# Weight preparation and the first tiles in another order, in a layer of two spectral FFNs and a causal product on eight cores

### What does this kernel compute?

```python
# x: (8, 4096, 1024); wq: (1024, 1024); wf = w_freq_real + i * w_freq_imag: (1024, 1024)
def ffn(x):   # fft, product with wf, real part of the inverse fft
    return jnp.real(jnp.fft.ifft(jnp.einsum('bnd,do->bno', jnp.fft.fft(x), wf))) + bias
def attn(x):  # 16 heads of 64; no softmax
    q = (x @ wq) by heads; k = v = x by heads
    return jnp.tril(q @ k.T) @ v
x = x + 0.5 * ffn(layernorm(x))
x = x + attn(layernorm(x))
x = x + 0.5 * ffn(layernorm(x))
```

### What was edited?

- The exchanged row is loaded into a buffer of its own (wrow), at the start, and ScalarE copies it into the block in two halves. The sums and differences of block 0 are made in halves. The sums of block 3 move ahead of four uY operations.
- FFN 1 of tiles 0 and 1 (four units, the fourth in a bank of ps_P) is summed in three K steps: blocks 0, 4, 1, 5, then 2, 6, then 3, 7. Before, three units were summed in two steps (0, 4, 1, 5, 2, 6, then 3, 7), and the fourth came after.
- ScalarE makes the squares of the query weights' norm later, second(2) ahead of the norm of tile 2, second(3) ahead of that of tile 3, and the query weights and roots in another order.
- The planes (norm, high part, rest) of tiles 2 and 3 for the query product are made earlier in the first turn, on VectorE, ScalarE and GpSimd.
- The mean and variance of tiles 6 and 7 come from ScalarE (a Copy and a Square with accum_out over 1024 elements) and GpSimd, in place of bn_stats and bn_aggr on VectorE.

```diff
 block.tensor
-            for g, h in ((0, 0), (0, 1), (1, 0)):
+            pe.wait_ge(m_mx, 4)
+            pe.wait_ge(m_my, 4)
+            for g in range(2):
                 pe.wait_ge(m_t[1, g], 16)
-                pe.wait_ge(m_mx, 6)
-                pe.wait_ge(m_my, 6)
-                pe_ffn_part(pe, g, h, (0, 4, 1, 5, 2, 6), True, False)
+                for h in range(2):
+                    pe_ffn_part(pe, g, h, (0, 4, 1, 5), True, False)
+            pe.wait_ge(m_mx, 6)
+            pe.wait_ge(m_my, 6)
+            for g in range(2):
+                for h in range(2):
+                    pe_ffn_part(pe, g, h, (2, 6), False, False)
             pe.wait_ge(m_mx, 8)
             pe.wait_ge(m_my, 8)
-            for g, h in ((0, 0), (0, 1), (1, 0)):
-                pe_ffn_part(pe, g, h, (3, 7), False, True)
-            pe_ffn(pe, 1, 1, 1)
+            for g in range(2):
+                for h in range(2):
+                    pe_ffn_part(pe, g, h, (3, 7), False, True)
...
 block.scalar
-            se.wait_ge(m_fs, 2)
-            se.dma_start(wst[0][0:1, :], d_wf[512:513, :]).then_inc(m_drow, 16)
+            se.dma_start(wrow[0:1, :], d_wf[512:513, :]).then_inc(m_drow, 16)
+            se.wait_ge(m_drow, 16)
+            for n in range(2):
+                se.wait_ge(m_fs, n + 1)
+                se.copy(wst[0][0:1, 2048 * n:2048 * (n + 1)],
+                        wrow[0:1, 2048 * n:2048 * (n + 1)]).then_inc(m_row, 1)
...
+            for i in range(8, 16):
+                sc_first(se, i)
             for j in range(1, 4):
                 sc_square(se, 0, j)
-            for i in range(8, 16):
-                sc_first(se, i)
...
-            sc_square(se, 1, 0)
             sc_ffn_weight(se, 0)
-            sc_square(se, 1, 1)
-            sc_square(se, 1, 2)
             sc_second(se, 1)
-            sc_square(se, 1, 3)
+            for j in range(4):
+                sc_square(se, 1, j)
             sc_ffn_weight(se, 1)
+            sc_second(se, 2)
             sc_norm(se, 1, 2)
             sc_planes(se, 1, 2)
-            sc_second(se, 2)
             sc_ffn_weight(se, 2)
+            sc_second(se, 3)
             sc_norm(se, 1, 3)
-            sc_second(se, 3)
             sc_planes(se, 1, 3)
...
-            for i in range(4):
+            for i in range(8):
                 sc_query_weight(se, 0, i)
             sc_planes(se, 2, 0)
-            for i in range(4, 8):
-                sc_query_weight(se, 0, i)
+            for i in range(2):
+                sc_query_weight(se, 1, i)
+            sc_planes(se, 2, 1)
+            for i in range(2, 6):
+                sc_query_weight(se, 1, i)
             sc_root(se, 0, 0)
-            sc_planes(se, 2, 1)
+            for i in range(6, 8):
+                sc_query_weight(se, 1, i)
             sc_root(se, 0, 1)
-            for i in range(8):
-                sc_query_weight(se, 1, i)
+            sc_root(se, 1, 0)
...
+                if P == 0:
+                    sc_sum(se, a6)
+                    sc_sum(se, b6)
+                    sc_sum_squares(se, a6)
+                    sc_sum_squares(se, b6)
                 if P < NP - 3:
                     sc_norm(se, 1, a6)
...
 block.vector
-            ve_sums(ve, 0, ((0, 1), (1, 2)))
+            ve_sums(ve, 0, 0, 1)
             ve_cosines(ve, 0, 0)
+            ve_differences(ve, 0, 0, 1)
+            ve_sums(ve, 0, 1, 2)
             ve_sines(ve, 0, 0)
+            ve_differences(ve, 0, 1, 2)
+            ve_cosines(ve, 0, 1)
             ve_spectrum(ve, 0, 0)
-            ve_differences(ve, 0)
-            ve_cosines(ve, 0, 1)
             ve_sines(ve, 0, 1)
...
-            ve_ffn(ve, 1, 0, 0)
-            ve_bn(ve, 2, 0, 0)
-            ve_ffn(ve, 1, 0, 1)
-            ve_bn(ve, 2, 0, 1)
-            ve_aggr(ve, 2, 0)
             ve_rest(ve, 1, 3)
-            ve_ffn(ve, 1, 1, 0)
-            ve_bn(ve, 2, 1, 0)
+            for g in range(2):
+                for h in range(2):
+                    ve_ffn(ve, 1, g, h)
+                    ve_bn(ve, 2, g, h)
+                ve_aggr(ve, 2, g)
             ve_norm(ve, 2, 0)
...
 in the first turn of the main loop (P == 0)
+                    ve_bn(ve, 2, a2, 0)
+                    ve_bn(ve, 2, a2, 1)
                     ve_rest(ve, 1, 4)
+                    ve_aggr(ve, 2, a2)
+                    ve_bn(ve, 2, b2, 0)
+                    ve_bn(ve, 2, b2, 1)
                     ve_rest(ve, 1, 5)
+                    ve_aggr(ve, 2, b2)
...
-                if P < NP - 3:
+                if 0 < P < NP - 3:
                     ve_bn(ve, 1, a6, 0)
                     ve_bn(ve, 1, a6, 1)
                     ve_aggr(ve, 1, a6)
```

More of the change, by code:

```diff
@@ L88, in build_program @@
         m_drow = sem("m_drow")
+        m_row = sem("m_row")
         m_tu = sem("m_tu")
@@ L126, in build_program @@
         m_nr = sem("m_nr")
+        m_as = sem("m_as")
+        m_nm6 = sem("m_nm6")
+        m_aq = sem("m_aq")
+        m_var = sem("m_var")
         m_rs = {k: sem("m_rs%d" % k) for k in (1, 2, 3)}
@@ L158, in build_program @@
               for k in (1, 2, 3)}
+        asum = E0(nc.sbuf_tensor("asum", [128, 2], F32))
+        asq = E0(nc.sbuf_tensor("asq", [128, 2], F32))
+        negm = E0(nc.sbuf_tensor("negm", [128, 2], F32))
         nmr = [E0(nc.sbuf_tensor("nmr%d" % j, [128, 1], F32)) for j in range(2)]
@@ L200, in build_program @@
         sc, sbias, R2, R3 = tensors(S0, ["sc", "sbias", "R2", "R3"], 1024, F32)
+        with contextlib.ExitStack() as S1:
+            wrow, = tensors(S1, ["wrow"], 4096, F32)
         with contextlib.ExitStack() as S1:
@@ L365, in _, with mv_count @@
             sy.wait_ge(m_dbias, 16)
+        def mv_count(k, g):
+            return g - 1 if k == 1 and g >= 8 else g + 1
         def gp_scales(gp, m, undo):
@@ L383, in gp_rstd @@
         def gp_rstd(gp, k, g):
-            gp.wait_ge(m_mv[k], g + 1)
+            gp.wait_ge(m_mv[k], mv_count(k, g))
             if g >= 2:
@@ L395, in gp_rstd, with gp_negmean, gp_rstd_sums @@
                                  op1=ALU.mult).then_inc(m_nr, 1)
+        def gp_negmean(gp, g):
+            c = g - 6
+            gp.wait_ge(m_as, c + 1)
+            gp.tensor_scalar(negm[:, c:c + 1], asum[:, c:c + 1], -1.0 / D, None,
+                             op0=ALU.mult).then_inc(m_nm6, 1)
+        def gp_rstd_sums(gp, g):
+            c = g - 6
+            gp.wait_ge(m_aq, c + 1)
+            gp.wait_ge(m_n[1], g - 1)
+            r2 = rstd[1][g % 2]
+            gp.tensor_scalar(r2[:, 0:1], asq[:, c:c + 1], 1.0 / D, EPS, op0=ALU.mult,
+                             op1=ALU.add).then_inc(m_var, 1)
+            gp.wait_ge(m_var, c + 1)
+            gp.tensor_tensor(r2[:, 1:2], r2[:, 0:1], sexp[:, 0:1], op=ALU.pow).then_inc(m_rs[1], 1)
+            gp.wait_ge(m_rs[1], g + 1)
+            gp.wait_ge(m_nm6, c + 1)
+            gp.tensor_tensor(nmr[g % 2][:, :], negm[:, c:c + 1], r2[:, 1:2],
+                             op=ALU.mult).then_inc(m_nr, 1)
         def gp_bias(gp, k, g):
@@ L437, in _ @@
                 gp.memset(st[j][:, :].bitcast(F32), 0.0).then_inc(m_sz, 1)
+            gp.wait_ge(m_pv[1], 4)
+            gp_bias(gp, 1, 3)
             gp_rstd(gp, 2, 0)
             gp_rstd(gp, 2, 1)
-            gp_bias(gp, 1, 3)
             gp_rstd(gp, 1, 4)
@@ L446, in _ @@
                 a6, b6 = 2 * P + 6, 2 * P + 7
-                if P < NP - 2:
+                if P == 0:
+                    gp_rstd(gp, 2, a2)
                     gp.wait_ge(m_pv[1], b4 + 1)
                     gp_bias(gp, 1, a4)
-                    if P:
-                        gp.wait_ge(m_pv[3], bm + 1)
+                    gp_rstd(gp, 2, b2)
+                    gp.wait_ge(m_sb, s_index(b, 0) + 1)
+                    gp_bias(gp, 1, b4)
+                elif P < NP - 2:
+                    gp.wait_ge(m_pv[1], b4 + 1)
+                    gp_bias(gp, 1, a4)
+                    gp.wait_ge(m_pv[3], bm + 1)
                     gp_bias(gp, 1, b4)
@@ L455, in _ @@
                     gp_bias(gp, 3, am)
-                gp_rstd(gp, 2, a2)
-                gp_rstd(gp, 2, b2)
+                    gp_rstd(gp, 2, a2)
+                    gp_rstd(gp, 2, b2)
                 if P:
@@ L460, in _ @@
                     gp_bias(gp, 3, bm)
-                if P < NP - 3:
+                if P == 0:
+                    gp_negmean(gp, a6)
+                    gp_negmean(gp, b6)
+                    gp_rstd_sums(gp, a6)
+                    gp_rstd_sums(gp, b6)
+                elif P < NP - 3:
                     gp_rstd(gp, 1, a6)
@@ L484, in pe_bank @@
                     pe.wait_ge(m_e[x], 2 * y + z + 1)
-            return ps_D[n % 3]
+            return unit_bank(item)
         def pe_ffn(pe, k, g, h):
@@ L529, in pe_scores @@
                 pe.wait_ge(m_ma, i)
+            else:
+                pe.wait_ge(m_e[1], 4)
             for v, q in ((0, qX), (1, qY)):
@@ L728, in sc_norm @@
```

(99 more changed lines are left out.)

20 lines of the change are left out of this document (10 added, 10 removed).

### Where does the old version spend its time?

The page is one execution under the profiler, slowest core; times in us unless marked ns, Lnnn a source line. Parts: engine busy times, 40 slices in busy tenths (PEclk is TensorE's granted clock), DMA queues, the critical chain, the costliest instruction groups (busy, mean ns, idle before and its releaser), DMA issues.

```text
span 953.3 us, 21294 instructions; the slowest of 8 cores (934.0 to 953.3 us)
## 1 busy us (share of the span) xinstructions
PE 890.5 (93%) x7892; PEld 566.6 (59%) x7892; DVE 754.1 (79%) x985; ACT 349.9 (37%) x411; POOL 279.3 (29%) x326
## 2 busy tenths in 40 slices
PE   0789779899999999999999999999999999999887
PEld 0567336565664757575757575666666665657653
DVE  4878778978586787979797969697979787858783
ACT  3656536252332334342424243433333333313220
POOL 0224422051231324142423232323323232302121
PEclk9989798878888999999999999999999999999999
DMA  8864636342434738373737464555454545232432
GB/s 257 272 171 105 170 67 139 85 89 45 106 73 89 134 67 156 67 155 46 166 57 138 86 136 84 126 88 123 90 121 97 117 91 125 53 89 46 116 62 89
DMA packets 213942, 104.74 MB, mean 110 GB/s; under 512 B 201169, under 2 KB 201297, under 8 KB 212817
## 3 DMA queue, kind: packets, MB, share of 16 engines
q1 hardware_dynamic: 213840, 103.37, 49.4%
q10 hardware_dynamic: 2, 0.02, 0.0%
HBM read 36.26 MB, written 16.78 MB: 56 GB/s over the span
## 4 chain that ended last, share of the span: by engine, by line
PE 77%; DVE 9%; issue 5%; DMA 3%; ACT 3%; POOL 2%; DVEq 0%; ACTq 0%; SPq 0%; POOLq 0%
PE ps_D L493 42%; PE ps_D L520 22%; PE ps_P L537 4%; PE ps_O L581 3%; PE ps_O L570 3%; PE ps_S L552 2%; DMA wst<-wf 2%; PE ps_D L503 1%; DVE bnst L964 1%; PE ps_all L605 1%; PE ps_all L607 1%; DVE R L995 1%; DMA R<-x 1%; DVE fold L1045 1%; ACT nb L729 1%
## 5 line engine op out<-in xcount | busy, mean ns | idle before, releaser
L493 PE MATMUL ps_D<-wMX,pT 128*128 128x512 f16 x1000 | 245.8, 390 | 3.0 <-DMA pT<-tk 2.1
L493 PE MATMUL ps_D<-wMY,pT 128*128 128x512 f16 x1000 | 244.2, 388 | 0.0
L400 POOL TENSOR_TENSOR R<-R,sbias 128x1024 f32<-128x1024 f32 x64 | 156.5, 2447 | 279.7 <-DVE sp L1019 135.7
L493 PEld LDWEIGHTS ps_D<-wMY,pT 128*128 128x128 f16 x1000 | 99.7, 100 | 124.2 <-issue 25.5
L493 PEld LDWEIGHTS ps_D<-wMX,pT 128*128 128x128 f16 x1000 | 93.5, 100 | 114.1 <-issue 25.7
L520 PE MATMUL ps_D<-qT,wQX 128*128 128x256 f16 x1024 | 139.4, 281 | 11.4 <-ACT wQX L846 6.6
L520 PE MATMUL ps_D<-qT,wQY 128*128 128x256 f16 x1024 | 138.8, 281 | 0.0
L964 DVE BATCH_NORM_STATS2 bnst<-R 128x6 f32<-128x512 f32 x192 | 123.9, 679 | 3.6 <-DMA R<-x 0.5
L995 DVE SCALAR_TENSOR_TENSOR R<-ps_D,scal,R 128x512 f32<-128x512 f32 x128 | 94.8, 741 | 36.9 <-PE ps_D L493 34.1
L761 ACT ACTIVATE sp<-sc 128x1024 f16<-128x1024 f32 x64 | 67.7, 1057 | 147.0 <-DVE sc L1011 147.0
L988 DVE SCALAR_TENSOR_TENSOR tk<-tk,nb 128x1024 f16<-128x1024 f16 x64 | 80.0, 1250 | 49.0 <-ACT tk L744 49.0
(11 more groups left out here) (87 smaller groups left out, 897.2 us busy)
## 6 DMA issues: line engine op xcount, KB each, us to landing
R<-x SPq DMA_DIRECT2D x32, 512.0 KB, 6.5
out<-R SPq DMA_DIRECT2D x31, 512.0 KB, 2.9
wst<-wf SPq DMA_DIRECT2D x8, 1024.0 KB, 20.4
wqA<-wq SPq DMA_DIRECT2D x12, 512.0 KB, 8.1
tst<-tab SPq DMA_DIRECT2D x2, 1024.0 KB, 17.8
wqB<-wq SPq DMA_DIRECT2D x4, 512.0 KB, 6.3
pT<-tk SPq DMA_TRANSPOSE x64, 4.4
sbias<-bias SPq DMA_DIRECT2D x1, 512.0 KB, 14.7
```

The source lines that it names most:

```text
L400: gp.tensor_tensor(r[:, :], r[:, :], sbias[:, :], op=ALU.add).then_inc(m_b[k], 1)
L493: last = pe.matmul(out[:, :], t[:, 1024 * v + 128 * kb:1024 * v + 128 * kb + 128], w[:, 1024 * kb + 512 * h:1024 * kb + 512 * (h + 1)], st ...
```

### How long did it take before?

| | us |
|---|---|
| median of 3 runs | 954.35 (953.81 to 954.9) |
| the profiled execution's own time | 954.7 |
| its span, core 5, the slowest | 953.3 |
| span of cores 0 to 4 | 951.1 to 952.9 |
| span of cores 6 and 7 | 934.0 and 935.1 |
| PE busy, core 5 | 890.5 (93%) |
| VectorE busy | 754.1 (79%) |
| ScalarE busy | 349.9 (37%) |
| GpSimd busy | 279.3 (29%) |

### What did the forecast say?

The prediction took PE to bound the main loop, so only its idle time before about 200 us could be won. Its terms, 7 - 3 + 1 + 3 + 2 = 10 us, gave 944 us, range 935 to 951.

### Faster or slower?

Run time went down by 4.3%.

| | us |
|---|---|
| before, median of 4 executions | 954.08 (953.21 to 954.9) |
| changed, median of 4 executions | 913.41 (912.71 to 913.73) |
| ratio, 95% interval | 0.957 (0.955 to 0.959) |
| changed, profiled execution and its span (core 2) | 912.71, 911.3 |
| spans of the eight cores, changed | 907.0 to 911.3 |

The kernel became 40.7 us faster. The forecast was 944 us, 935 to 951.

A forecast was written before the change was run, and what follows sets the result against it.

The forecast's parts named there:

- 7 us of the hole filled: PE's 7.1 us wait at 98 to 106 us for wMY of the third step: 7 us of it counted as filled.
- The new order removes idle time of VectorE but little work, so here 3 us are given back: At the waits for the query weights' roots, PE arriving earlier would wait longer: 3 of the 7 us lost again.
- the roots' own order wins 1: At the 6.6 us of waits for the query weights' roots, the changed order of the roots gains 1 us.
- At 180 to 200 us PE is idle 4 us: 3 us: PE idle behind the norm of tile 6: four bn_stats leaving VectorE and earlier statistics on ScalarE gain 3 us.
- VectorE runs ahead by about 2 us at the start: At the start, the copied row and the halves let VectorE run ahead, a gain of about 2 us.
- The clock as the way to the other side: Denser work drops the clock from 110 us on; 50 us more at 0.81 cost 10 us, ending at 957; slower: chance 0.11.

### Why was the prediction wrong?

**Direction right, size wrong; the main cause.** The kernel took 913.4 us where 944 was forecast. Of the 40.7 us of the first comparison, 25 belong to the change: with no core held at a granted clock of 0.81 it took the slowest core from 938.5 to 913.2 us (0.973, 0.971 to 0.975). A typical core, the median over cores that were not held there, went from 934.9 to 909.4. The change won them by other orders of the lists, with some work moved from VectorE to ScalarE, up to turn 1 of the main loop: VectorE stood idle 26.4 in place of 45.1 us up to turn 1's second state product, and did 5.3 us less work there (one core that kept its clock). That VectorE, rather than TensorE, set the pace there is argued from three measurements. TensorE's own order of the K blocks was worth 1.3 us. Filling its holes with matmuls of no use won nothing (typical core 935.4 beside 935.2 us). And in the first turn a core at a mean clock of 0.79 lost only 1.4 us of 49.6 to one at 0.89. The other 15 us of the first comparison are a stretch at 0.81. The kernel before had it on six cores of the profiled execution, and its other times, 953 to 955 us, say the same; the changed kernel had it on none of that visit.

**"7 us of the hole filled", of which 3 are given back.** The prediction took TensorE's wait for the third weight step, 7.1 us, as the largest gain, net 4, and saw two ways to it: four units that start with the K blocks already there, and squares taken from ahead of a copy on ScalarE. With TensorE's order of the K blocks alone put back, the typical core lost 1.3 us and the slowest nothing measurable: the first FFN units started 6 us later and the first query unit only 2.6. With ScalarE's order put back, which is squares behind the copies of the first product and norms behind the second copies, the typical core lost 5.0 us, and the first FFN units started 3.5 to 5.5 us later. The two together are 6.3 us, near the 7 by size, but the larger part came from ScalarE's order and not from filling the hole, and the run does not part the squares from the norms.

**"The new order removes idle time of VectorE but little work, so here 3 us are given back, and the roots' own order wins 1".** This is the step that failed most, a net loss of 2 us where 8.1 us were won. With the lists of query weights, planes and FFN adds put back alone, the typical core lost 8.1 us and TensorE's wait for the roots of the query weights came back at 6.6 us. The prediction had taken VectorE as nearly full there, 8.74 of 10 us, but that row is the stretch from 100 to 110 us, ahead of the FFN units. Where TensorE waited for the roots, from 130 to 150 us, VectorE had room on the same core:

```profile
130.00:140.00 10.00, 7.24 (x62) 3.26 (x60) 7.60 (x9) 2.86 (x2) 1.79 (x1) 1.00 0.40 77
140.00:150.00 10.00, 7.60 (x56) 6.26 (x57) 7.91 (x13) 9.92 (x13) 0.00 (x0) 0.83 0.31 74
```

The third of the busy times is VectorE's, 7.60 and 7.91 of 10 us. From the first FFN unit to the first query unit, on a core that kept its clock, VectorE was busy 27.82 of 35.5 us before and 32.70 of 34.9 after: 5.5 of its 7.7 idle us there could be filled with work. That this work stood in the way later is read from the next stages, 4.5 and 5.7 us shorter, and not from a run of its own.

**"At 180 to 200 us PE is idle 4 us: 3 us".** With the first turn put back alone, 8.0 us were lost. On a core that was not held, the stage from the first to the second state product of turn 1 took 15.2 us with the turn put back and 9.5 in the changed kernel: 3.8 us less idle, near the term, and 1.9 us less of the same matmuls, as the mean clock was 1.00 in place of 0.79. The prediction priced the hole by its idle time and put the clock behind it at nothing. A further 2.9 us were lost ahead of that stage, where the prediction saw no hole. Nor was the 4 us a good reading: it is a fixed window on the slowest core. A core that was not held had 7.3 us idle in the same window, 180 to 200 us; by stage, from one state product to the next, the two had 4.5 and 5.4 us.

**"VectorE runs ahead by about 2 us at the start".** 3.4 us with the start alone put back; the right way.

**The sum.** The terms were 7 for the weight steps, a net loss of 2 at the query, 3 for the first turn and 2 for the start, 10 us. Measured by putting back they are 6.3, 8.1, 8.0 and 3.4, 25.8 us. So 10 of the missing 15 are the query lists and 5 the first turn.

**The clock as the way to the other side.** The prediction let the stretch at 0.81 come earlier and last longer, and end at 957 us. It took the stretch for granted in the kernel before, although two of the eight cores did not have it and were done in 934 and 935 us. That was a second term of up to 17 us of which the sum had nothing, and that it fell on the side of the gain was luck. Filling three holes of the kernel before with matmuls of no use made no fewer pairs fall (7 of 24 executions with a pair held down, the kernel before 4 of 34 beside them), and the changed kernel itself fell in 3 of 5 executions on one visit, when the kernel before did in 1 of 17. What decides when it comes is still open, and so is whether the change makes it rarer or more frequent: on another visit the kernel before had it in 7 of 7 executions, and the changed kernel with one part put back in 11 of 21. That the first comparison had it on one side alone is not shown to be the change's doing.

### What carries over to other kernels?

When all engines have holes in a stage, look for the engine with the least of them and see what its list waits for; here VectorE had 45 us of idle time up to turn 1 against TensorE's 55, and the orders of work around it were worth 3 to 8 us each, while closing TensorE's largest hole by its own order alone was worth 1 us of 7. Read such holes by stage, from one product to the next, and on a core that is not held at a lower clock: in the first turn the held core showed 6.9 us of idle time where the other showed 9.7. Before a difference is put down to a change, compare the spans and the granted clock of every core on both sides: two cores of the kernel before already showed 934 us.

### What did the runs show of the hardware?

The granted clock knows a third value beside its two levels of 1.2 and 2.4 GHz: 0.81 of the full clock. It took the two cores of a pair (0 and 1, 2 and 3, and so on) at once, for 158 to 162 us in the traces, and then let go under the same load; it began between 103 and 153 us, never earlier. Most executions with a pair held down had a slowest core 13 to 25 us behind one with none, and the kernel before with its holes filled 5 to 13 us; in a trace of that one the stretch lay at about 104 to 268 us. Executions without a trace show longer ones: mean clocks of 0.81 to 0.88 on all four cores of a die, and 1030 to 1078 us, came in six executions, of the kernel before (2), with the start put back (2), with the query lists put back (1) and with the holes filled (1). The kernel before, the changed kernel and the traces with the K steps, the query lists and ScalarE's order put back all had a pair held. One visit to a chip had cores held down on the kernel before in 7 of 7 executions, a later one to the same chip in 1 of 17.

The Trainium skill, "TensorE: Matmul & The Clock Gate", section "Seeing it yourself", tells of a peak-current limiter that takes the whole die to 13/16 of the clock, 1.95 GHz, once three of its cores run dense matmuls, and holds it while the load lasts. The value agrees with the 0.81 of these rows. Its extent does not: in the profile of the changed kernel above cores 0 and 1 had it and cores 2 and 3, on the same die and with the same work, stayed at 0.994 and 0.996, and it ended at about 271 us while PE stayed fully busy.

A fall to the lower level, on the other hand, came only behind holes (in the kernel before on all eight cores after 98 to 104 us, where PE stood idle for several us), and keeping PE busy through them kept the clock up but won nothing: 935.4 beside 935.2 us on the typical core.
